# Four graph layers in one kernel: constant rows made by VectorE from transposed weights, loads reordered, first and last calls written out

## What was changed

The row sums that are needed once (W2 with gamma, W2 with beta, W_l3 with the attention vectors, and the sums of W_l2 and W_l3) are taken by VectorE along the free axis, over copies of the weights that are loaded in the other orientation. TensorE turns the resulting columns into rows with twelve 128x128 transposes. The sum over W1 stays on TensorE. The late loads get three semaphores in place of one, identity, the first graph's x and W1 are loaded sooner, and five more tensors are loaded: w2_rows (512 KB), gamma_row, beta_row, attn_row and wl2_t (256 KB each); the column forms of beta and attn are dropped. Each engine's first and last calls are written out, each list in its own order; the steady loop between has the same stages, partly in another order within a step.

```diff
@@ sync @@
+            sp.dma_start(identity[:], ident).then_inc(ident_loaded, 16)
             load_adj(0)
-            sp.dma_start(identity[:], ident).then_inc(ident_loaded, 16)
+            sp.dma_start(x_in[:, 0, 0], x[0][:, 0]).then_inc(x00_loaded, 16)
+            sp.dma_start(w1[:], w1_t).then_inc(w1_loaded, 16)
             sp.dma_start(xt_in[:, 0, 1:GROUP], x_t[0][:, 1:GROUP]).then_inc(xt_loaded[0], 16)
...
-            for dst, src in late:
-                sp.dma_start(dst, src).then_inc(late_loads, 16)
+            for dst, src in ((gamma_col[:], gamma_c), (w2_g[:], w2_t)):
+                sp.dma_start(dst, src).then_inc(w2_loaded, 16)
+            for dst, src in ((w2_rows[:], w2), (gamma_row[:], gamma.partition_broadcast(P)),
+                             (beta_row[:], beta.partition_broadcast(P)),
+                             (b2_row[:], b2.partition_broadcast(P))):
+                sp.dma_start(dst, src).then_inc(w2_rows_loaded, 16)
+            for dst, src in ((attn_row[:], attn.partition_broadcast(P)), (wl3[:], w_l3), (wl3_t[:], w_l3_t),
+                             (wl2_t[:], w_l2_t), (wl2[:], w_l2), (bl2_row[:], b_l2.partition_broadcast(P))):
+                sp.dma_start(dst, src).then_inc(wl_loaded, 16)
@@ tensor @@
-            def constant_rows():
...
+            def w2_constant_rows():
+                pe.wait_ge(w2_cols_made, 2)
+                for c in range(KT):
+                    pe.transpose(chunk(bank_sh, c), w2_cols[:, c:c + 1].to_broadcast([P, P]), identity[:])
+                for c in range(KT):
+                    mm = pe.transpose(chunk(bank_conv2, c), w2_cols[:, KT + c:KT + c + 1].to_broadcast([P, P]),
+                                      identity[:])
+                mm.then_inc(rows_made, 1)
+            def layer_constant_rows():
+                pe.wait_ge(wl_cols_made, 1)
                 pe.wait_ge(an_ready, GROUP)
...
+                for i, psum in enumerate((bank_l2, bank_l3)):
                     for c in range(KT):
...
+                        pe.transpose(chunk(psum, c), wa_cols[:, i, c:c + 1].to_broadcast([P, P]), identity[:])
+                    for c in range(KT):
+                        mm = pe.transpose(chunk(psum, KT + c), wl_sums[:, i, c:c + 1].to_broadcast([P, P]),
+                                          identity[:])
+                mm.then_inc(wl_rows_made, 1)
...
             def step(s):
-                stage(conv1_aggregate, s, 3)
+                stage(l3_aggregate, s, 7)
                 stage(adjacency, s, 0)
-                stage(l3_aggregate, s, 7)
...
-            run(step, 11, 7)
+            def fill():
+                l0_project(0)
+                first_degree_rows()
+                w1_column_sums()
+                adjacency(0)
+                l0_aggregate(0)
+                adjacency(1)
+                adjacency(2)
+                l0_project(1)
+                adjacency(3)
+                l0_aggregate(1)
+                conv1_aggregate(0)
+                l0_project(2)
+                conv1_product(0)
+                l0_aggregate(2)
+                adjacency(4)
+                w2_constant_rows()
+                conv1_aggregate(1)
+                adjacency(5)
+                layer_constant_rows()
...
+            fill()
+            for s in range(11, 63):
+                step(s)
+            drain()
@@ vector @@
+            def weighted_sums(out, w, row, products):
+                for c in range(KT):
+                    ins = dve.tensor_tensor_reduce(products[:, c], w[:, c], row, 1.0, 0.0,
+                                                   ALU.mult, ALU.add, out[:, c:c + 1])
+                return ins
+            def gamma_columns():
+                dve.wait_ge(w2_rows_loaded, 4 * 16)
+                weighted_sums(w2_cols[:, 0:KT], w2_rows, gamma_row[:],
+                              out_st[:, 0].rearrange("p (c t) f -> p c (t f)", c=KT)).then_inc(w2_cols_made, 1)
...
+            def layer_columns():
+                dve.wait_ge(wl_loaded, 6 * 16)
+                for a in range(2):
+                    weighted_sums(wa_cols[:, a], wl3, attn_row[:, a], junk[:, a])
+                dve.tensor_reduce(wl_sums[:, 0], wl2_t[:], AX.X, ALU.add)
+                dve.tensor_reduce(wl_sums[:, 1], wl3_t[:], AX.X, ALU.add).then_inc(wl_cols_made, 1)
```

More of the change, by code:

```diff
@@ L19, with build @@
 GROUP = 4
-def build(nc, x, x_t, adj, adj_t, ident, w0_t, w1_t, b1, gamma, beta, w2_t, b2, w_l2, b_l2,
-          w_l3, w_l3_t, attn, degrees_dram, out):
+def build(nc, x, x_t, adj, adj_t, ident, w0_t, w1_t, b1, gamma_c, gamma, beta, w2_t, b2, w_l2, b_l2,
+          w_l2_t, w_l3, w_l3_t, attn, w2, degrees_dram, out):
     G, P, _, F = x.shape
@@ L733, in step @@
[L733 to L751, removed]
+                stage(round_ax3, s, 8)
+                stage(scale_x3, s, 8)
+                stage(keep_adj, s, 1)
+                stage(shift_l3, s, 10)
+                stage_group(edge_weights, s, -2)
+                stage(round_sh, s, 5)
+                stage(variance, s, 9, "l3")
+                stage(exp_elu, s, 8)
+                stage(round_ax, s, 6)
@@ new lines, in step, with fill @@
+                stage(leaky, s, 7)
+                stage(variance, s, 3, "l0")
+                stage(norm_l3, s, 10)
+                stage(exp_att, s, 7)
+                stage(relu_u, s, 4)
+                stage(variance, s, 4, "l1a")
+                stage(variance, s, 5, "l1b")
+                stage(keep_pb, s, 2)
+                stage(round_xt, s, 0)
+                stage(round_z, s, 3)
+            def fill():
+                round_xt(0)
+                round_w0(0)
+                round_w0(1)
+                edge_weights(0)
+                keep_pb(0)
+                round_xt(1)
+                round_xt(2)
+                keep_adj(0)
+                edge_weights(4)
+                keep_adj(1)
+                round_w1()
+                scale_w2()
+                keep_adj(2)
+                variance(0, "l0")
+                round_xt(3)
+                keep_adj(3)
+                keep_pb(1)
+                round_z(0)
+                variance(1, "l0")
+                keep_pb(2)
+                keep_adj(4)
+                round_z(1)
+                keep_adj(5)
+                round_xt(4)
+                relu_u(0)
+                keep_adj(6)
+                keep_adj(7)
+                edge_weights(8)
+                round_w2()
+                variance(0, "l1a")
+                relu_u(1)
+                round_sh(0)
+                variance(1, "l1a")
+                variance(2, "l0")
+                round_xt(5)
+                keep_pb(3)
+                round_sh(1)
+                round_z(2)
+                round_wl()
+                variance(0, "l1b")
+                variance(3, "l0")
+                round_xt(6)
+                keep_pb(4)
+                round_ax(0)
+                relu_u(2)
+                variance(2, "l1a")
+                round_z(3)
+                variance(1, "l1b")
+                variance(4, "l0")
+                round_xt(7)
+                keep_pb(5)
+                round_sh(2)
+                scale_x3(0)
+                round_ax(1)
+                edge_weights(12)
+                relu_u(3)
+                leaky(0)
+                variance(3, "l1a")
+                keep_adj(8)
+                variance(2, "l1b")
+                keep_adj(9)
+                round_z(4)
+                variance(5, "l0")
+                exp_att(0)
+                round_xt(8)
+                keep_adj(10)
+                keep_pb(6)
+                round_sh(3)
+                scale_x3(1)
+                round_ax3(0)
+                relu_u(4)
+                round_ax(2)
+                leaky(1)
+                variance(4, "l1a")
+                exp_att(1)
+                variance(6, "l0")
+                variance(3, "l1b")
+                exp_elu(0)
+                round_xt(9)
+                keep_pb(7)
+                round_ax3(1)
+                round_z(5)
+                variance(0, "l3")
+                round_sh(4)
+                scale_x3(2)
+                exp_elu(1)
+                shift_l3(0)
+                norm_l3(0)
+                leaky(2)
+                round_ax(3)
+                relu_u(5)
+                variance(1, "l3")
+                variance(5, "l1a")
+                exp_att(2)
+                variance(4, "l1b")
+                shift_l3(1)
+                variance(7, "l0")
+                norm_l3(1)
+                round_xt(10)
+                round_z(6)
+                round_ax3(2)
+                keep_pb(8)
+                round_sh(5)
+                scale_x3(3)
+                exp_elu(2)
+                relu_u(6)
+                round_ax(4)
+                leaky(3)
+                variance(6, "l1a")
+                variance(2, "l3")
+                exp_att(3)
+                variance(5, "l1b")
```

(237 more changed lines are left out.)

780 lines of the change are left out of this document (639 added, 141 removed).

## The computation

```python
# x (64,128,256), adj (64,128,128), mostly zeros, with a filled diagonal
x = LN(x + relu(concat(x, adj @ x / max(deg, 1e-6)) @ W0.T))
# hypergraph conv: H = (adj != 0); w = adj[:, 0, :]; Dn = 1/(H w); Be = 1/colsum(H)
#   hconv(v, W, b) = Dn * (H @ (Be * (H.T @ (v @ W.T)))) + b
h = LN(relu(hconv(x, W1, b1)), gamma, beta)         # 512 wide
x = LN(x + hconv(h, W2, b2) + x)
x = LN(x + adj @ (x @ Wl2 + bl2) / deg)
Wh = x @ Wl3; e = leaky_relu(Wh @ a[:256] + (Wh @ a[256:]).T)
att = softmax(where(adj > 0.5, e, -9e15), axis=1)
out = LN(x + elu(att @ Wh))
```

## Where the time went without the edit

| the profiled execution | |
|---|---|
| its own time | 611.55 us |
| span of the trace | 609.8 us |
| PE busy | 579.3 us, 95% |
| DVE busy | 543.9 us, 89% |
| ACT busy | 490.0 us, 80% |
| POOL busy | 465.7 us, 76% |
| DMA in the first 15 us | 286 GB/s |
| one weighted row sum on DVE, 128x256 (L1047) | 425 ns |

### Profiler output for the unedited kernel

How to read it: one execution, slowest core, us unless ns; L and a number is a source line. 1 busy time by engine, 2 the same in 40 slices (tenths; PEclk the granted TensorE clock), 3 DMA queues, 4 the chain that set the end, 5 groups by cost and what they waited for, 6 DMA issues and landing times.

```text
span 609.8 us, 16541 instructions
## 1 busy us (share of the span) xinstructions
PE 579.3 (95%) x3944; PEld 529.8 (87%) x3944; DVE 543.9 (89%) x2303; ACT 490.0 (80%) x1563; POOL 465.7 (76%) x832
## 2 busy tenths in 40 slices
PE   4879999999999999999999999999999999999972
PEld 2658999999999999999999999999999999999862
DVE  3498899999999999999999999999999999898882
ACT  2366788888888888888888888888888888888764
POOL 1367888888888888888888888888887888886641
PEclk9899999999999999999999999999999999999995
DMA  8503012220402223130212313040221312000000
GB/s 286 167 1 107 17 70 53 71 88 4 140 17 71 89 71 88 52 107 2 96 62 72 88 70 88 6 152 3 71 88 69 89 60 64 36 3 27 11 35 35
DMA packets 18094, 41.53 MB, mean 68 GB/s; under 512 B 4304, under 2 KB 4816, under 8 KB 18000
## 3 DMA queue, kind: packets, MB, share of 16 engines
q1 hardware_dynamic: 18000, 40.48, 20.5%
HBM read 32.05 MB, written 8.42 MB: 66 GB/s over the span
## 4 chain that ended last, share of the span: by engine, by line
PE 83%; POOL 6%; issue 5%; DVE 2%; SPq 2%; DMA 1%; ACT 1%; POOLq 0%; DVEq 0%; ACTq 0%
PE bank_l L468 9%; PE bank_conv L468 9%; PE bank_conv L469 9%; PE bank_l L469 9%; PE bank_conv L471 9%; PE bank_l L471 9%; PE bank_agg L491 8%; PE bank_sh L491 8%; PE bank_l L491 4%; PE bank_l L486 4%; PE bank_adj L461 2%; POOL rstd_l L1171 2%; PE bank_adj L542 2%; DMA wl<-in_w_l 1%; POOL s_l1a L1176 1%
## 5 line engine op out<-in xcount | busy, mean ns | idle before, releaser
L1171 POOL TENSOR_TENSOR rstd_l<-var_eps_l,minus_half 128x1 f32<-128x1 f32 x192 | 123.0, 651 | 38.4 <-ACT squares_l L700 38.3
L700 ACT ACTIVATE squares_l<-y,shift_l 128x256 f32<-128x256 f32 x128 | 64.5, 504 | 24.9 <-DVE shift_l L776 24.9
L468 PE MATMUL bank_l<-wl_hi,ax_hi 128*128 128x256 f32 x256 | 72.8, 305 | 3.6 <-DVE ax_lo L1023 2.8
L1171 POOL TENSOR_TENSOR rstd_l1a<-var_eps_l1a,minus_half 128x1 f32<-128x1 f32 x64 | 36.4, 568 | 46.8 <-ACT squares_l1a L700 46.8
L491 PEld LDWEIGHTS bank_sh<-s_l1a,h 128*128 128x128 f32 x512 | 66.9, 191 | 5.7 <-POOL s_l1a L1176 2.6
L491 PE MATMUL bank_sh<-s_l1a,h 128*128 128x128 f32 x512 | 67.9, 276 | 1.5 <-POOL s_l1a L1176 1.5
L469 PE MATMUL bank_l<-wl_lo,ax_hi 128*128 128x256 f32 x256 | 67.2, 285 | 0.0
L468 PE MATMUL bank_conv<-w_hi,sh_hi 128*128 128x256 f32 x256 | 64.3, 283 | 0.0
L469 PE MATMUL bank_conv<-w_lo,sh_hi 128*128 128x256 f32 x256 | 64.1, 283 | 0.0
L700 ACT ACTIVATE squares_l1a<-h,shift_l1a 128x512 f32<-128x512 f32 x64 | 46.4, 725 | 19.2 <-DVE shift_l1a L776 19.2
L1226 POOL TENSOR_TENSOR xt_lo<-xt_in,xt_hi 128x256 fp32r<-128x256 f32 x64 | 48.2, 754 | 17.3 <-ACT xt_hi L617 17.3
(11 more groups left out here) (134 smaller groups left out, 2095.9 us busy)
## 6 DMA issues: line engine op xcount, KB each, us to landing
x_in<-in_x_nodes SPq DMA_DIRECT2D x16, 512.0 KB, 4.6
out_x<-out_st SPq DMA_DIRECT2D x16, 512.0 KB, 5.5
xt_in<-in_x_feats SPq DMA_DIRECT2D x15, 512.0 KB, 3.7
a_in<-in_adj_rows SPq DMA_DIRECT2D x16, 256.0 KB, 5.8
at_in<-in_adj_cols SPq DMA_DIRECT2D x16, 256.0 KB, 5.7
deg_row<-degrees_dram SPq DMA_DIRECT2D x15, 256.0 KB, 4.8
w_raw<-in_w_t SPq DMA_DIRECT2D x2, 256.0 KB, 3.1
w<-in_w_t SPq DMA_DIRECT2D x1, 512.0 KB, 7.4
```

The source lines that it names most:

```text
L468: pe.matmul(psum, hi[c], w_hi[:, c], start=(c == 0), stop=False)
L700: act.activation(squares[n][:, r], Y[n][:, r], ACT.Square, scale=WIDTH[n] ** -0.5, bias=shift[n][:, r:r + 1], accum_out=var_eps[n][:, r:r ...
L1171: pool.tensor_tensor(rstd[n][:, r:r + 1], var_eps[n][:, r:r + 1], minus_half[:], ALU.pow).then_inc(rstd_ready[n], 1)
```

## Expected

The prediction took TensorE as gapless in the steady part, so only fill and drain could change: 6 us plus 2.5 us, 8.5 us off 611.55 or 613.69 us. It predicted 604.0 us, range 598 to 611 us.

## On the chip

The kernel now needs 1.6% less time.

The changed kernel takes 603.05 us in the median of four runs (602.01 to 604.76), against 611.99 us (four runs, 608.91 to 614.3) for the kernel before on the same chip. The ratio is 0.9843, with a 95% interval of 0.9806 to 0.9879: 8.9 us off, which is clear of the noise. The profiled execution took 602.01 us, with a span of 600.2 us against 609.8 us before.

A forecast was written before the change was run, and what follows sets the result against it.

The forecast's parts named there:

- The drain term: Pipeline's end, 575 to 600 us: a written-out order takes some of TensorE's 3.2 and 4.5 us idle; 2.5 us saved.
- the fill: Pipeline's start: transposes replace 8.8 us of constant rows, freeing TensorE at least 5.7 us; 6 us saved.
- the steady loop: Steady part, TensorE busy 209.92 of 210.00 us: same matmuls kept, so no change expected.
- the strongest way to a slower result: Reordered loop opens 0.1 us in some 52 TensorE steps, fill held by later loads: 617 us; slower by over 1% 0.05.
- the twelve transposes: Fill, TensorE: twelve transposes replace the constant rows and take about 3.2 us at most, from four in 1.05 us.
- The last late load: Fill: 1.5 MB more loads at 286 GB/s push it some 5.2 us back, from 19.28 to about 24.5 us.
- the layer rows: Fill: they come at about 28.5 us, no earlier than before, but with more graph work behind them.
- VectorE, at 13.81 of 15 us: Fill, 30 to 45 us: VectorE's centring and splitting of weights holds back part of what TensorE gained.

## Review

### Why the total was right and its parts were not

I forecast 604.0 us with a range of 598 to 611 us, and 603.05 us was measured. The drain term held within its noise; the fill was put some 4 us too high and the steady loop, which gained 4.6 us, at nothing. That the two errors cancelled was luck.

**The main cause.** Of 9.6 us between the profiled executions, 4.6 us lie between graph 10 and graph 57, in the steady loop; 2.3 us lie in the fill and 2.7 us behind graph 57. A graph costs 8.599 us in place of 8.705 us. Two side effects of the change bring this, and neither is what the change's summary names. First, the new list of tensors moved the working tensors by 2112 bytes in SBUF. With an unused tensor of 1984 bytes put in, which brings each working tensor back to its old place modulo 4096 bytes, the kernel took 606.09 us in place of 603.05 us and a graph cost 8.658 us: the twelve 256-wide matmuls of the second hypergraph product went from 1.38 back to 1.44 us. Second, a short wait is gone. In the kernel before, TensorE waited 0.2 us in every fourth graph for the attention scores scaled by GpSimd, 0.05 us a graph. With the new orders within a step and the old placement this wait is gone, and the remaining 0.047 us of 8.705 us with it. No single swap explains that: with the one swap on TensorE undone, in the new placement, a graph cost 8.639 us, but by another wait, of 0.2 us in every fourth graph, for VectorE to free a PSUM bank.

**The step that failed: "The loop keeps the same matmuls, so I expect nothing there."** The matmuls were the same, and TensorE was busy 209.92 of 210.00 us. But a busy TensorE is not one at a fixed pace, and this busy time hides waits of 0.2 us. As the strongest way to a slower result I had named a reordered loop that opens a gap of 0.1 us a graph on TensorE. The loop gained 0.106 us a graph. That the size agrees is chance: over half of it was placement, which I had not thought of, and the rest was a wait that the new orders closed and did not open.

Here the same matmuls, at a granted clock of 1.00, stood 115 or 120 ns apart with nothing changed but addresses, so in this kernel the pace depended on placement. The Trainium skill, page "TensorE: Matmul & The Clock Gate", section "Back-to-back issue gap", gives 262 cycles at 2.4 GHz for a 256-wide matmul on its own, about 109 ns, and says that in a stream of weight loads and matmuls both set the spacing. By its section "Step-by-step: what each phase is for" the weight load has a read port of its own and takes no read bandwidth from the running matmul. The runs show 6 to 11 ns more than the first figure, and a spacing that moves with addresses alone; the measurement decides.

**The fill was mis-sized: 6 us forecast, 1.6 to 2.3 us measured.** What I said of the work was right and even low: the twelve transposes took 1.3 us, where I had allowed 3.2 us from rows at half clock, in place of 8.8 us of constant matmuls. The last late load landed at 24.6 us, where I had 24.5 us, and the layer rows came at 29.8 us, where I had 28.5 us. That time taken from TensorE can come through was shown in the old kernel: with six constant matmuls in place of sixteen, some 4.7 us of TensorE's work was gone and the kernel took 4.3 us less. In the new order most of the freed time was given back as waits. In the first 90 us TensorE was busy 72.8 us in place of 76.0 us, so it idled 3.2 us more. The term that failed is what I let pass of the freed time: I took 6 us of it as gained, while TensorE had to wait for the other engines and the loads in the first graphs, up to 2.8 us at the second aggregation of the hypergraph layer.

**The clock was not the cause.** After waits around 16 to 21 us TensorE ran at 1.2 GHz up to about 28 us, with 512-wide matmuls 0.43 us apart and not 0.23 us. The Trainium skill, the same page, section "What's actually happening", says that the array runs at 1.2 GHz when it has been idle; by that rule, the trace agrees, with a granted clock of 0.77 from 15 to 30 us where it had been 0.89. The difference is worth (0.89 - 0.77) x 15 = 1.8 us of work at full clock, an estimate from these two figures. It did not decide when graph 10 came. Three traces with one and the same fill had 0.77, 0.89 and 1.00 granted in this stretch and reached graph 9 at 96.80, 96.86 and 97.50 us. In the last, TensorE was done with its products earlier and then waited 4.0 us in place of 2.8 us at the same place.

**Later loads were part of this, VectorE's added sums were not.** I had thought that VectorE, at 13.81 of 15 us, would hold the fill. With the five added loads gone and sums of the same size kept, graph 10 came at 103.44 us in place of 105.08 us, and the kernel took 600.82 us, 2.2 us less. By the chain of waits, the added loads delayed a small store and the adjacency of the third group, which landed at 32.4 us in place of 27.2 us, and ScalarE took that up before the squares for which GpSimd and TensorE waited. With the loads kept and the sums cut to 16 columns, graph 10 came no earlier (106.39 us), at 604.1 us. So some 2 us of the shortfall of about 4 us are the loads, and none of it is the added sums. The rest stays open. TensorE still waited 2.1 us at that place without the added loads. Whether VectorE's centring and splitting of the weights hold it, or the order on ScalarE and GpSimd, was not tried.

**The drain was about right: 2.5 us forecast.** With the steady order kept to the end on all engines the kernel took 605.06 us in place of 603.05 us, and from graph 57 to the end it took 94.0 us in place of 90.6 us. The kernel before took 93.3 us for this, of which its slower loop explains some 0.6 us; with that same drain, in the run with six constant matmuls, it took 95.2 us. So the size of this term is known to a microsecond or two and no better.

**What stays open.** Which tensor's address matters, and through which port or bank, was not isolated: the pad moves all working tensors together, those of the other engines too. Only one size of pad was run. Which of the new orders removed the wait for the attention scores was not isolated either.

### What to carry to other kernels

When TensorE is gapless, still compare the cost of one tile in the steady loop before and after a change, by the starts of the same instruction many tiles apart: 0.1 us times 47 was half of this gain, and no busy share showed it. If a change adds or removes SBUF tensors, try it once more with a pad that restores the old addresses, before a gain or a loss is put down to what the change was for. Work taken off a busy engine in the fill is worth its time only if the engine finds other work ready; else a part comes back as waits. When two traces of the same code differ in the clock of a stretch, compare when both reach a later point before the clock is blamed.

### What the runs showed of the hardware that was not expected

- Matmuls of 256 columns on split float32 weights stood 120 ns apart with one placement of the working tensors and about 115 ns apart with another, at a granted clock of 1.00 in both. The 512-wide product of the first hypergraph step went slightly the other way: 1.464 us before, 1.486 us after, 1.465 us with the old placement.
- The pace after the change switches between two levels within a run: the twelve matmuls take 1.36 to 1.38 us for several graphs, then 1.41 or 1.42 us for a few. With the old placement it is 1.42 to 1.44 us throughout.
- How much clock is granted is a matter of the run. In three traces with one and the same fill the granted clock from 15 to 30 us was 0.77, 0.89 and 1.00. In the drain, with one and the same order, it was 1.00 from 575 to 590 us in the kernel before and 0.86 with six constant matmuls, and from graph 57 to the end they took 93.2 and 95.2 us. Eighteen executions of the kernel before had spans of 607.3 to 610.6 us at a mean granted clock of 0.981 to 0.988, and of 611.7 to 613.4 us at 0.976 to 0.980.
- One of the ten executions with six constant matmuls took 727.7 us at a mean granted clock of 0.747; the other nine took 606.76 to 609.4 us at 0.980 to 0.987.
- A store of 2 KB took 10.79 us from its issue to its landing while megabytes of loads were queued ahead of it; the median of these stores over the whole kernel was 1.6 us.
